# First choice of experts moved into the second small expert layer, one row per token, slots over partitions

**Profiler page.** One profiled execution on the slowest core, in us unless ns is written; L12 is line 12 of the kernel. 1 busy time (PEld: TensorE's weight loads), 2 busy tenths in 40 slices (PEclk: granted clock), 3 DMA queues, 4 the chain that ended last, 5 costly groups with the idle time before them and its releaser, 6 DMA issues. The chain is left out here.

```text
span 2786.7 us, 53361 instructions
## 1 busy us (share of the span) xinstructions
PE 2368.0 (85%) x17192; PEld 2042.4 (73%) x17192; DVE 1886.8 (68%) x3680; ACT 1591.5 (57%) x3017; POOL 1305.3 (47%) x1188
## 2 busy tenths in 40 slices
PE   6976659867699997379999999999999774999994
PEld 5864447744699997368888887888788542999994
DVE  5543546454588886658886885888588562788885
ACT  4332224243588886157775775777477351788884
POOL 0000000057488887055553553555355076578885
PEclk9985569977799998689999999999999887999997
DMA  8435100042688886192000000000000022787886
GB/s 316 183 72 82 38 13 1 17 116 102 168 208 203 208 205 150 58 343 100 0 1 1 0 0 1 0 0 1 1 0 0 19 94 90 206 209 202 203 206 170
DMA packets 197043, 277.90 MB, mean 100 GB/s; under 512 B 51456, under 2 KB 137280, under 8 KB 196800
## 3 DMA queue, kind: packets, MB, share of 16 engines
q1 hardware_dynamic: 132416, 225.37, 26.4%
q0 software_dynamic: 64512, 50.96, 9.5%
HBM read 157.42 MB, written 143.79 MB: 108 GB/s over the span
## 5 line engine op out<-in xcount | busy, mean ns | idle before, releaser
L2106 DVE TENSOR_REDUCE att_bias<-low 128x1 f32<-128x1024 f32 x256 | 312.2, 1219 | 182.2 <-PE low L1892 182.1
L2033 ACT CAST att_turned_hi<-high 128x512 fp32r<-128x512 f32 x512 | 275.3, 589 | 255.6 <-PE high L1902 248.0
L1378 POOL DMA_INDIRECT moe_a_sum<-moe_a_e_y,moe_a_e_row x192 | 308.9, 1609 | 84.4 <-issue 63.9
L1378 POOL DMA_INDIRECT moe_b_sum<-moe_b_e_y,moe_b_e_row x192 | 305.2, 1589 | 90.1 <-issue 67.5
L2147 DVE TENSOR_TENSOR att_turned_lo<-high,att_turned_hi 128x512 fp32r<-128x512 f32 x512 | 327.1, 680 | 1.7 <-ACT att_turned_hi L2033 1.7
L2076 POOL TENSOR_TENSOR att_raw<-att_raw,att_cos 128x512 f32<-128x512 f32 x64 | 82.0, 1281 | 485.3 <-ACT att_raw L2008 485.3
L2012 ACT ACTIVATE att_probs<-low,att_bias 128x1024 f32<-128x1024 f32 x256 | 288.7, 1128 | 15.8 <-DVE att_bias L2106 15.7
L1902 PE MATMUL high<-ident,att_probs 128*128 128x128 f32 x2048 | 267.2, 274 | 0.1
L1902 PEld LDWEIGHTS high<-ident,att_probs 128*128 128x128 f32 x2048 | 237.3, 141 | 38.2 <-issue 2.8
L1913 PE MATMUL high<-att_turned_hi,mla_latent 128*128 128x512 f32 x512 | 217.4, 425 | 1.1 <-DVE att_turned_lo L2147 1.1
L1892 PE MATMUL low<-mla_keys_hi,att_query_hi 128*128 128x512 f32 x512 | 207.1, 405 | 10.1 <-POOL att_query_lo L2080 5.3
(11 more groups left out here) (442 smaller groups left out, 6834.4 us busy)
## 6 DMA issues: line engine op xcount, KB each, us to landing
slots_x<-zero SPq DMA_DIRECT2D x128, 390.0 KB, 5.1
moe_a_e_x<-slots_x SPq DMA_DIRECT2D x64, 390.0 KB, 4.2
moe_b_e_x<-slots_x SPq DMA_DIRECT2D x64, 390.0 KB, 4.6
moe_a_e_w<-in_l_gate_up SPq DMA_DIRECT2D x64, 368.0 KB
moe_b_e_w<-in_l_gate_up SPq DMA_DIRECT2D x64, 368.0 KB
moe_a_e_rows<-in_l_down SPq DMA_DIRECT2D x64, 128.0 KB
moe_b_e_rows<-in_l_down SPq DMA_DIRECT2D x64, 128.0 KB
moe_a_e_rows<-in_l_down SPq DMA_DIRECT2D x128, 48.0 KB
```

Source lines behind the costliest of these rows:

```text
L1378: pool.indirect_dma_start(out=core.sums[name][par], out_offset=bass.IndirectOffsetOnAxis(ap=row[par][:, j:j + 1], axis=0), in_=y[par][:, j ...
L2033: act.copy(turned_hi[par][:, 4 * q:4 * q + 4, j * P:(j + 1) * P], B[4 + q][:, :].rearrange("p (c k) -> p c k", k=P)).then_inc(hi_done[q], 1)
L2106: dve.tensor_reduce(bias[:, j % 2:j % 2 + 1], core.scores[j % 2][:, :], AX, ALU.max, negate=True).then_inc(bias_done, 1)
```

**Old kernel.**

| what | us |
| --- | --- |
| median of 3 runs | 2787.22 (2786.37 to 2793.61) |
| the profiled execution's own time | 2788.46 |
| its span in the profile | 2786.7 |
| TensorE busy in the span | 2368.0 (85%) |
| VectorE busy | 1886.8 (68%) |
| ScalarE busy | 1591.5 (57%) |
| GpSimd busy | 1305.3 (47%) |

**Computes.**

```python
x = x + 0.5 * _L0_ffn_ref(_layernorm(x), ...)     # 8 experts, top 2, width 96
x = x + _L0_attn_ref(_layernorm(x), ...)          # test-time-training attention
x = x + 0.5 * _L0_ffn_ref(_layernorm(x), ...)     # "ffn_b"
x = x + 0.5 * _L1_ffn_ref(_layernorm(x), ...)     # "moe_a": 64 experts, top 6, width 176, shared expert 352
x = x + _L1_attn_ref(_layernorm(x), ...)          # latent attention, 16 heads
x = x + 0.5 * _L1_ffn_ref(_layernorm(x), ...)     # "moe_b"

# _L1_ffn_ref
C = CAP_FACTOR * ((A + E - 1) // E)               # 384
scores = jax.nn.softmax(x @ gate_w.T, axis=-1)
topk_w, topk_idx = jax.lax.top_k(scores, TOP_K)
topk_w = topk_w / (topk_w.sum(-1, keepdims=True) + 1e-20)
pos = jnp.arange(A) - offsets[se]                 # place among the rows of one expert
valid = pos < C
g = jnp.einsum('ecd,efd->ecf', buf, w_gate)
u = jnp.einsum('ecd,efd->ecf', buf, w_up)
eo = jnp.einsum('ecf,edf->ecd', jax.nn.silu(g) * u, w_down)
y = jnp.zeros_like(x).at[st].add(gathered)
return y + _shared_swiglu(hidden_states, sh_gate, sh_up, sh_down)
```

**Change tried.** The routing of moe_a becomes a class, `Route`, whose steps are called inside the block of ffn_b: from its group 2 on, group g carries the choosing, weighing, picking and locating of routing group g - 2 and the normalisation of group g - 1; the rest and the shared expert come behind ffn_b's last group in the same block. GpSimd scatters behind its own work for that layer. moe_b keeps a routing block of its own, from the same class. The group loops of both small layers and of the projection are unrolled. A token has one row, the normalised values themselves with its number, its six experts and six shares behind them; each expert finds its share again by comparing the six numbers with its own. Slot 128j + p lands in partition p of column j. The absorbed products move into the projection block of the attention.

```diff
-ROW = D + 4
-AT, SHARE = D, D + 1
+ROW = D + 16
+AT, EXPERTS, SHARES, PAD = D, D + 1, D + 1 + K1, D + 1 + 2 * K1
...
@@ small_moe_stage, VectorE's part of a group
+                    if route and g >= 2 and c == 1:
+                        route.choose(dve, g - 2)
+                    if route and g >= 2 and c == 2:
+                        route.weigh(dve, g - 2)
+                    if route and g >= 1 and c == 3:
+                        dve.wait_ge(added, GT * g + 1)
+                        route.norm.vector_moments(dve, g - 1)
+                    if route and g >= 1 and c == 4:
+                        route.xn(dve, g - 1)
+                    if route and g >= 2 and c == 4:
+                        route.pick(dve, g - 2)
+                    if route and g >= 2 and c == 5:
+                        route.locate(dve, g - 2)
...
+            if route:
+                route.vector_start(dve)
             dve.sem_inc(gated, 2)
...
@@ small_moe_stage, TensorE's part of a group
+                    if route and g >= 2:
+                        if c == 0:
+                            route.scores(pe, g - 2)
+                        if c == 3:
+                            route.places(pe, g - 2, [(norm.xg_done, min(g + 2, GROUPS))])
+                    if route and g >= 1 and c == 5:
+                        route.norm.tensor(pe, g - 1, [(score_read, min(g + 2, GROUPS))] +
+                                          ([(route.places_read, g - 1), (route.score_done, g - 1)] if g >= 2 else []), (g - 1) % 2)
...
@@ small_moe_stage, TensorE behind the last group
+                route.places(pe, before, [])
+                shared.tensor_start(pe)
...
+                shared.gate_up(pe, 0, 0)
+                shared.gate_up(pe, 0, 1)
+                route.norm.tensor(pe, last, [(route.score_done, last), (route.places_read, last)], last % 2)
+                shared.gate_up(pe, 0, 2)
+                route.scores(pe, last)
+                shared.down(pe, 0)
+                shared.gate_up(pe, 1, 0)
+                shared.gate_up(pe, 1, 1)
+                route.places(pe, last, [(route.norm.xt_done, last + 1)])
+                shared.gate_up(pe, 1, 2)
+                shared.down(pe, 1)
+                for g in range(2, GROUPS):
+                    for c in range(shared.NC):
+                        shared.gate_up(pe, g, c)
+                    shared.down(pe, g)
+                shared.tensor_end(pe)
...
@@ small_moe_stage, GpSimd
+            if route:
+                route.scatter_start(pool)
+                for g in range(GROUPS):
+                    route.scatter(pool, g)
+                route.scatter_end(pool)
...
+    def vector_start(self, dve):
...
+        dve.wait_ge(self.weights_in, 64)
+        dve.tensor_copy(self.earlier[:, :], self.earlier_f[:, :]).then_inc(self.consts, 1)
...
+    def scatter(self, pool, g):
+        pool.wait_ge(self.slots_done, g + 1)
+        pool.sem_inc(self.begun, 1)
+        for j in range(GT):
+            for k in range(K1):
+                at = self.slot_now[g % 2][:, j * K1 + k:j * K1 + k + 1]
+                pool.indirect_dma_start(out=self.core.slots_x, out_offset=bass.IndirectOffsetOnAxis(ap=at, axis=0),
+                                        in_=self.rows[g % 2][:, j, :], in_offset=None, bounds_check=SLOTS - 1,
+                                        oob_is_err=False).then_inc(self.scattered[g % 2], 16)
...
-            def copies(g):
-                rows_free(act, g)
-                act.wait_ge(norm.xn_done, g + 1)
-                for j in range(GT):
-                    last = act.copy(out_rows[g % 2][:, j, :, 0:D],
-                                    norm.xn[g % 2][:, j, :].unsqueeze(1).to_broadcast([P, K1, D]))
-                last.then_inc(copies_done, 1)
...
@@ big_moe_experts
-        x_view = core.slots_x.rearrange("(e p j) d -> p e (j d)", p=P, j=CT)
+        x_view = core.slots_x.rearrange("(e j p) d -> p e j d", p=P, j=CT)
...
-                dve.tensor_copy(sent[:, at(e), :, :].rearrange("p a j i -> p (a j) i"), x[par][:, :, AT:AT + 2]
-                                ).then_inc(kept, 1)
+                dve.scalar_tensor_tensor(shares[par][:, :, :], x[par][:, :, EXPERTS:SHARES], numbers[:, at(e)],
+                                         x[par][:, :, SHARES:PAD], ALU.is_equal, ALU.mult).then_inc(shares_done, 1)
+                dve.tensor_copy(row_f[:, at(e), :].rearrange("p a j -> p (a j)"), x[par][:, :, AT]).then_inc(kept, 1)
+                dve.wait_ge(shares_done, e + 1)
+                dve.tensor_reduce(share[:, at(e), :].rearrange("p a j -> p (a j)"), shares[par][:, :, :], AX, ALU.add
+                                  ).then_inc(share_done, 1)
...
@@ mla_project, TensorE and ScalarE
+                if g:
+                    absorbed.products(pe, g - 1)
...
+                if g:
+                    absorbed.copies(act, g - 1)
```

More of the change, by code:

```diff
@@ L182, in __init__ @@
         self.rstd = sb("ln_rstd", [P, GT])
-        self.xn = [sb(f"xn{i}", [P, GT, D]) for i in range(buffers)]
-        self.xg = sb("xg", [P, DK, GW])
+        self.xn = [sb(f"xn{i}", [P, GT, width]) for i in range(buffers)]
+        self.xg = sb("xg", [P, DK, GW]) if keep_xg else None
         self.xt = (xt or sb("xt", [P, DK, TOKENS])) if keep_xt else None
@@ L243, in copy @@
                                   bias=self.shift[:, k:k + 1], scale=self.scale[:, k:k + 1])
-        for k in range(DK):
-            last = copy(self.xg[:, k, :], k)
-        last.then_inc(self.xg_done, 1)
+        if self.xg is not None:
+            for k in range(DK):
+                last = copy(self.xg[:, k, :], k)
+            last.then_inc(self.xg_done, 1)
         if self.keep_xt:
@@ L367, in small_moe_stage, with _ @@
         added = sem("added")
+        if route:
+            route = Route(core, ctx, route, sem, B[7], CLEARED)
+        shared = route and route.shared
         block = ctx.enter_context(nc.Block())
+        if route:
+            @block.sync
+            def _(sp):
+                route.sync(sp)
         if first_use:
@@ L446, in _ @@
                 pe.wait_ge(w_lo_done, 2)
-            over_buffered_groups(pe, group)
+            for g in range(GROUPS):
+                group(g, g % 2, None, g == GROUPS - 1)
+            if route:
+                route.scores(pe, GROUPS - 2)
             for j in range(GT):
                 down(GROUPS - 1, 1, j)
+            if route:
+                before, last = GROUPS - 2, GROUPS - 1
+                route.places(pe, before, [])
+                shared.tensor_start(pe)
+                pe.wait_ge(gated, C0 * GROUPS + 2)
+                pe.wait_ge(weighted, C0 * GROUPS + 1)
+                pe.wait_ge(added, TILES + 1)
+                shared.gate_up(pe, 0, 0)
[14 more added lines that the diff above has]
+                shared.tensor_end(pe)
         @block.scalar
@@ L474, in group @@
                     act.activation(silu[c % 2][:, :], B[2 * (c % 2)][:, :], ACT.Silu).then_inc(silu_done, 1)
+                    if route and g >= 1 and c == 5:
+                        route.norm.scalar_copies(act, g - 1)
                     act.wait_ge(weighted, n + 2)
@@ L480, in group @@
                         split(g + 1, 1 - par)
+                    if route and g >= 2:
+                        if c == 0:
+                            route.copy_scores(act, g - 2)
+                        if c == 2:
+                            route.exp(act, g - 2)
+                    if route and g >= 1 and c == 4:
+                        route.norm.scalar_std(act, g - 1)
             norm.scalar_std(act, 0)
@@ L493, in _ @@
                 act.copy(w_hi[2][:, :], raw[2][:, :]).then_inc(w_hi_done, 1)
-            over_buffered_groups(act, group)
+            for g in range(GROUPS):
+                group(g, g % 2, None, g == GROUPS - 1)
+            if route:
+                before, last = GROUPS - 2, GROUPS - 1
+                route.copy_scores(act, before)
+                route.exp(act, before)
+                route.norm.scalar_std(act, last)
+                shared.scalar(act, 0, 0)
+                shared.scalar(act, 0, 1)
+                route.norm.scalar_copies(act, last)
+                shared.scalar(act, 0, 2)
+                route.copy_scores(act, last)
+                route.exp(act, last)
+                for g in range(1, GROUPS):
+                    for c in range(shared.NC):
+                        shared.scalar(act, g, c)
         @block.gpsimd
@@ L508, in _ @@
             split(0, 0)
-            over_buffered_groups(pool, group)
+            for g in range(GROUPS):
+                group(g, g % 2, None, g == GROUPS - 1)
+            if route:
+                route.scatter_start(pool)
+                for g in range(GROUPS):
+                    route.scatter(pool, g)
+                route.scatter_end(pool)
         @block.vector
@@ L599, in _ @@
                 split_weights(2)
-            over_buffered_groups(dve, group)
```

(150 more changed lines are left out.)

305 lines of the change are left out of this document (198 added, 107 removed).

**Estimate beforehand.** The prediction took GpSimd's 96 scatters, not TensorE's shared expert, to limit the routing stage, and TensorE to be fully busy in the expert loop. Terms: 2787 - 45 + 5 - 2 + 3 = 2748 us, range 2725 to 2772.

**Effect.** The edit cost 0.67% of the run time.

| | us |
| --- | --- |
| before, median of 5 runs | 2788.72 (2786.37 to 2793.61) |
| after, median of 5 runs | 2807.8 (2805.06 to 2813.05) |
| ratio after to before | 1.0067, 95% interval 1.0051 to 1.0083 |
| span in the profile, before and after | 2786.7 and 2803.2 |

The change makes the kernel 0.7% slower. The forecast was 2748 us. The windows view of the kernel after (columns as in the earlier trace rows) shows three stretches: the small layer's third group with routing woven in, the 30 us behind the layer's end, and a piece of the expert loop.

What follows compares the result with a forecast made beforehand.

Steps and rivals of the forecast that it cites:

- that just fits: +3: Expert loop: three small VectorE operations replace one copy, some 0.4 us more per expert against waits of 0.6 each; +3 us.
- The way to slower that the forecast named: Expert loop: VectorE becomes the limit, 0.6 us for each of 128 experts gives back 77 us, about 2822 us; slower 0.04.
- the first expert load 45 us earlier: Routing of the first expert layer: scatters start inside the second small layer, first load near 670 instead of 715.9 us.
- both the scatters and TensorE's 85 us behind it end near 660: Behind the small layer: scatters and shared expert (57 us gate and up, down products near 80) finish together near 660 us.
- the layer's forecast end: Second small layer, with routing woven in: its end moves from about 550 to 570 to 575 us.
- 10 + 10 + 3 + 4 us behind 550: Small layer's end: 10 us for each of the last two groups, 3 for extra normalising, 4 for the router weights' wait.
- 12 us for each of two groups: Small layer's last two groups: each receives some 12 us of VectorE work, VectorE having 9.9 us free.
- The absorbed products were forecast at +5: Attention's projection stage: these products move there from a hidden place, costing 5 us.
- For moe_b's routing the forecast was -2: Last expert layer: the first scatter no longer waits for copies, gaining 2 us.
- The wait for the router weights was forecast at +4: Second small layer: the wait on these weights ahead of the first normalisation adds 4 us.

**Why the prediction was wrong.**

The forecast was 2748 us, 1.4% faster, and the kernel became 0.7% slower, 2807.8 us.

**The main cause of the slowdown: small VectorE operations on a ring of waits.** The step that failed was "that just fits: +3": VectorE waited 0.6 us in every expert step of the loop, the new operations needed some 0.4 us, so the wait would take them up. The cost per expert was sized right (0.37 us) and the wait was read right (0.55 us). Wrong was to take a wait for room that is free at any place. VectorE waited for ScalarE's xt_hi (the high part of the turned rows); ScalarE waited 0.78 us in the same step for VectorE's hidden_a (a part of the hidden layer). Two engines that wait for each other in each step form a ring, and what lies between a signal received and a signal sent has no slack: the step shown in the timeline grew from 5.76 to 6.13 us, by all of the 0.37 us. The operations were put between VectorE's first operation behind xt_hi and hidden_a, on the ring, and the period, the time per expert, went from 5.83 to 6.13 us on average over the steps of both expert layers; between first load and last accumulating scatter the two layers took 19.0 and 16.4 us more, 35.4 in sum. With the same operations put at the end of VectorE's step, where it waits, the kernel took 2773.8 us, 34.0 less. With two such operations added at that place to the kernel before, it took 32.3 us more. The way to slower that the forecast named, VectorE becoming the limit of the expert loop, points at the right engine by the wrong mechanism: VectorE is not full, it still waits 0.55 us in a step. The chances of 0.03 for the same time and 0.04 for a longer one were too small.

**Slot order: no effect seen.** With the old order of slots put back alone the kernel took 2810.7 us against 2807.8, within the spread of the runs. The forecast gave it nothing, rightly as far as was tried: the old order was not tried with the small operations moved. The share of the accumulating DMAs in the profile's chain of waits, 7% after against 2% before, was no evidence that they set the time.

**Routing: right in kind, half in size.** The forecast had the first expert load 45 us earlier; it came 18.7 us earlier. The step that failed was "both the scatters and TensorE's 85 us behind it end near 660". The 85 us were right (from 610.1 us to the start of the last product at 693.5 they took 83.4), but they began at 610.1, 35 to 40 us after the layer's forecast end. By the trace this side ended the stretch, not the scatters: the first load came 3.7 us behind the start of the last shared product, and 14.4 us behind the last scatter, where 11.5 us were enough in the kernel before. The forecast left out that the row is now the normalised tile itself, in two buffers. Before, ScalarE copied the rows to tiles of their own, and the normalisation never waited for a scatter. Now the last group's rows wait for group 1's scatters to land: 13.7 us on VectorE. TensorE's shared expert, whose start signal VectorE gives behind these rows, waits 21.6 us. With three buffers the first load came another 14.1 us earlier and the kernel took 17.1 us less. The layer itself was mis-sized as well: its last add ends at 588.6 us in place of 550.5, where the forecast had 570 to 575; its own terms, 10 + 10 + 3 + 4 us behind 550, make 577. VectorE's busy time from 398.5 us to that add went from 80.4 to 123.2 us, 43 us more, where the forecast counted 12 us for each of two groups and 3 for normalising; that this set the layer's end was not tried. The Trainium skill ("Perfetto Trace Analysis", section "Optimization Strategy") says that a gap that repeats on the engine that should be saturated can mean that there is no room for the next tile. In this case's traces the gap that repeats, TensorE's 0.26 us in every step of the changed expert loop, went when the small operations were moved, with no buffer added; it was the single wait behind the layer that a buffer shortened, from 21.6 to 7.8 us.

**The small terms.** The absorbed products were forecast at +5; the stretch from the last scatter of moe_a to the attention's first product grew by 3.1 us. For moe_b's routing the forecast was -2; from the last product of the attention to the first load nothing changed beyond 0.1 us. The stretch that holds the attention and this routing is 1.8 us shorter, but within the attention's own products, so that the sum comes near the forecast there is luck. The wait for the router weights was forecast at +4; VectorE waits 2.7 us for them, and the small layer's first activation comes at 421.8 us in place of 418.5, +3.3.

**What is left.** With the operations off the ring and three buffers the kernel took 2756.2 us, 1.1% faster than before, 8 us from the forecast and inside its range. So the two causes account for 51.6 of the 59.8 us of the miss. The first load then came at 681.3 us, still 11 us later than forecast. Why the woven small layer ends 14 to 19 us later than forecast was not tried apart.

**What to carry to other kernels.**

When two engines each wait for the other in every step of a loop, their waits are the shape of the ring and not slack: follow from each wait to what ended it, and if it leads back to the same engine, what is put between the signals lengthens the step, here by 0.30 us on average for the 0.37 us added. Look for room after the last signal that others need: three operations moved there left the step at 5.82 to 5.85 us, and at their place on the ring they cost 35 us in all. Moving them moves their own signals too: TensorE then waited 6.7 us in 330 for loads. When a copy is removed and the tile itself becomes the source of a transfer, the tile's writer takes over the wait for the transfer, and may need more buffers; here a third one took a wait of 13.7 us away.

**What the runs showed of the hardware.**

Three small VectorE operations of 0.23, 0.28 and 0.17 us busy, 0.68 in sum, took 0.44 us from the first one's start to the start of the operation behind them, because their records overlap: they start 0.15, 0.20 and 0.09 us ahead of the next. The copy of 0.15 us busy for which they stand in took 0.06 us by the same reading. So the cost of small operations is read from their starts. The Trainium skill ("Perfetto Trace Analysis", section "Optimizing Scalar/DVE Operations") states that a profiled duration has a half that overlaps with the next instruction. The trace agrees that they overlap, by 0.24 of 0.68 us here, a third.

Loading an expert's rows in three pieces of 1088 bytes for each partition, where the kernel before has one of 3120, did not slow the loads: from issue to landing the median is 4.2 us before and after in the first expert layer, and 4.6 and 4.2 us in the last, at a DMA share of 0.87 before and 0.85 after between 740 and 780 us. The issuing row on the queue grew from 352 to 399 ns, and was 353 with the old order of slots put back.
